# Second mixer of a decoder layer: gates from the unnormalised rows, context gates placed in the first stage, and scores of two heads side by side

## The chip, the cores and the metric

The kernel runs on 8 cores of one Trainium2 chip. Two cores share one of the four batch entries: each computes the attention and the mixer for all 512 rows of its entry and the experts for its own 256. The cores don't talk to each other. The metric is the device time of the slowest core in microseconds.

## The reference, cut to what matters

Per batch entry `x` and `ctx` are 512 x 256. The change touches the second of the three parts.

```python
x2 = x + attention(layernorm(x))                  # 16 heads of 16, relative position bias, projection
q, k, v = layernorm(x2), ctx, ctx                 # the second mixer
gate_in = concatenate((q, k, v), -1)              # 768 channels
ig = gate_in @ igate_kernel + igate_bias          # 4 heads
fg = gate_in @ fgate_kernel + fgate_bias
# per head of 64 channels:
log_f = log_sigmoid(fg);  cs = concat(0, cumsum(log_f))
log_d = where(tri, (cs - cs.T)[1:, 1:] + ig.T, neg)
m = max(log_d, -1);  d = exp(log_d - m)
c = q @ (k.T / sqrt(64)) * d
n = maximum(sum(c, -1), exp(-m))
h = c / (n + 1e-6) @ v
h = h * rsqrt(mean(h ** 2) + 1e-6) * (1 + rms_scale)
x3 = x2 + h                                       # all heads
# then: small attention over layernorm(x3), and 8 dense experts weighted by a softmax gate
```

The attention, projection and expert formulas are left out here; the change does not touch them.

## The kernel before

Five engine programs (`sync`, `gpsimd`, `scalar`, `tensor`, `vector`) are written out by hand, one instruction after the other. An engine issues in program order, and each wait is on a counting semaphore. `attention_part` gives the first stage and `mixing_part` the rest; each engine runs its attention program and then its mixing program.

**First stage.** TensorE starts with `keep_warm(WARM_UP)`, 8 products without a use, then the bias lines (L411), the turns of the first norm (L396), the q and k products in three rounded parts (L427), `stack_rows` (L466, eight products of 32 rows into four banks) and the value products (L439). GpSimd meanwhile writes constants: it rounds the weights (L267), clears `q_apart` (L275), runs `Shared.constants` (k_pad, eps, ones, pick, lin_v, lowest, m_line, upto, pick), and last waits for `gate_loads` (two loads) and adds the k and v parts of the gate weights (`gate_ctx`, L838). Then it adds the projection bias to `x` (L280) and copies `ctxT` into `k_pad` (L286), in which each head's 64 rows are surrounded by zeros. A loop over 64 units (16 heads, 4 row tiles) follows, two units a turn: scores (L479), bias and row maximum on VectorE (L650), shift on GpSimd (L291, which TensorE waits for), four turns on TensorE (L502), exponential on ScalarE (L336). Every 16 units a group of heads is multiplied with the values (L514). `last_group` makes the last products, turns and the projection (L533), and at its end `context_gates` (L448): eight products of 64 columns of the context with `gate_ctx` repeated 8 times.

**Second mixer.** VectorE adds the projection into `x2` (L804), takes statistics (L1425, L1413) and normalises (L1435); TensorE turns the four row tiles (`turn_rows`, L1168), ScalarE and VectorE copy them to `xnT`, `gate_products` (L1178) gives the gates. VectorE adds the context part (`z_ctx`, L1494, L1500) and takes the magnitude (L1504), ScalarE Exp and Ln, VectorE the log sigmoid (L1507). TensorE forms the cumulative sums (L1245, L1247) and turns r = ig - cs (L1252); VectorE scans the running maximum (L1516). `stabiliser(h)` (L1208, L1214) spreads that line over a bank, `decays(h)` (L1042) are four exponentials on ScalarE over tiles of 512, 384, 256 and 128 columns, `mask(h)` (L991) on GpSimd cuts the diagonal tiles, `scores(h, tiles)` (L1198) multiplies `k_pad` by `xnT` on all 128 rows, `weights(h)` (L1448) on VectorE multiplies both, `values(h)` (L1225) are ten products with 65 columns. Then `head_sums(h)` (L1454 to L1468, with `square(h)` of ScalarE, L1047, in the middle), `rms_factor(h)` (L1051, L1054), `scaled_rows(h)` (L998) on GpSimd, and `head_output(h)` (L1473, L1478) on VectorE; for head 2 that last step is GpSimd's (L1010 to L1017). VectorE's order of heads is weights 0, 1; sums 0; weights 2; output 0; sums 1; weights 3; output 1; sums 2, 3; output 3.

Between these steps, ScalarE rounds the 8 pieces of expert 0's weights (`split_first`, L1060) and VectorE takes their low halves (`split_low(0, k)`, L1484): six of them in the mixer's first 10 us, two just ahead of the maxima of the small attention. Experts' weights have three buffers; `load_expert(3)` waits for all eight low halves.

**After it.** TensorE multiplies weights together ("fold", L1276, L1282) and biases (L1286, L1290, one column each), runs five fillers, and turns the rows of the second norm (L1168 again). The small attention goes up to L1349, and the 64 steps of the experts (L1363, L1378) follow to the end.

## Time and profile before

| | us |
|---|---|
| median of two runs | 252.47 (247.28 and 257.65) |
| the profiled execution | 247.59 |
| its span, slowest core | 245.9 |
| TensorE busy | 234.6 (95%), 1718 products |
| VectorE busy | 178.3 (73%) |
| ScalarE busy | 165.1 (67%) |
| GpSimd busy | 75.0 (30%) |

The profile is of one execution and shows, for every instruction of every core, its start and its time. "Busy" is a share of the span; TensorE's products are pipelined, so 95% is not its peak rate. The chain of waits is followed back from the last instruction, at each step to what released it. `PEclk` is the granted clock of TensorE, 1.00 for full. A number after x is a count of instructions; an f32 product is two instructions on TensorE, a turn or a rounded product one.

### The profile page before, as it was taken

What the parts mean: (1) busy time and instruction counts of PE and PEld (TensorE: products, weight loads), DVE (VectorE), ACT (ScalarE), POOL (GpSimd) and SP (SyncE); (2) the same over time, 40 slices, a digit from 0 to 9 for tenths busy, and PEclk for the clock granted to TensorE, in tenths of its full rate; (3) what the DMA queues carried; (4) which work ended last, traced back from release to release, by engine and by line L of the source; (5) the groups of instructions that cost most, each with busy time, mean ns of one, the idle gap of its engine ahead of it and who ended that gap; (6) DMA issues with size and microseconds to landing.
All of it is one profiled execution on the core that took longest, in us unless ns stands there. A gap on an engine that the chain in (4) does not pass through costs nothing.

```text
span 245.9 us, 4780 instructions; the slowest of 8 cores (243.6 to 245.9 us)
## 1 busy us (share of the span) xinstructions
PE 234.6 (95%) x1718; PEld 197.7 (80%) x1718; DVE 178.3 (73%) x450; ACT 165.1 (67%) x331; POOL 75.0 (30%) x134
## 2 busy tenths in 40 slices
PE   6999899999999999999998999999999999999994
PEld 5666686675665869667987578999999999999994
DVE  1668896686674639778987756888887888878642
ACT  4546687695773715764434227979999999999761
POOL 6599898576674500033335000000000000000000
PEclk9999999999999999999997999999999999999999
DMA  6699877358300299900000180054546381000001
GB/s 125 202 183 252 239 165 187 102 160 202 103 4 0 88 341 285 301 13 0 4 0 0 51 291 3 1 200 145 187 157 221 123 293 49 3 0 4 0 0 45
DMA packets 9287, 29.07 MB, mean 118 GB/s; under 512 B 3960, under 2 KB 5376, under 8 KB 8240
## 3 DMA queue, kind: packets, MB, share of 16 engines
q1 hardware_dynamic: 9136, 28.56, 39.4%
q8 instruction: 14, 0.23, 0.4%
q10 hardware_dynamic: 128, 0.20, 0.2%
q14 instruction: 9, 0.07, 0.1%
HBM read 28.43 MB, written 0.33 MB: 117 GB/s over the span
## 4 chain that ended last, share of the span: by engine, by line
PE 80%; DVE 10%; ACT 4%; issue 3%; DMA 2%; SPq 0%; DVEq 0%; POOL 0%; ACTq 0%
PE ps L1363 19%; PE ps L1378 18%; PE ps L502 10%; PE ps L479 5%; PE ps L514 5%; PE ps L1198 2%; PE ps L1225 2%; PE ps L1300 2%; DMA x_in<-in_x 2%; PE ps L427 2%; PE ps L1343 2%; PE ps L542 2%; PE ps L533 1%; PE ps L439 1%; PE ps L1168 1%
## 5 line engine op out<-in xcount | busy, mean ns | idle before, releaser
L1363 PE MATMUL ps<-x_half,w_half 128*128 128x256 f32 x384 | 56.0, 282 | 0.5 <-ACT x_half L1129 0.5
L650 DVE CUSTOM_DVE_ANT_0 biased<-ps,strip 128x512 f32<-128x512 f32 x64 | 41.6, 689 | 16.4 <-PE ps L479 15.8
L1363 PEld LDWEIGHTS ps<-x_half,w_half 128*128 128x128 f32 x384 | 49.8, 188 | 0.7 <-ACT x_half L1129 0.7
L291 POOL TENSOR_SCALAR biased<-biased,row_max 128x512 f32<-128x512 f32 x64 | 43.6, 699 | 16.4 <-DVE row_max L650 16.3
L1378 PE MATMUL ps<-w_half,h_hi 128*128 128x256 f32 x256 | 48.4, 282 | 0.0
L1484 DVE TENSOR_TENSOR w_half<-w_raw,w_half 128x512 fp32r<-128x512 f32 x64 | 43.7, 688 | 0.9
L336 ACT ACTIVATE probs<-ps 128x1024 f32<-128x1024 f32 x32 | 32.4, 1027 | 17.6 <-PE ps L502 17.4
L1632 DVE TENSOR_TENSOR h_lo<-ctxT,h_hi 128x256 fp32r<-128x256 f32 x64 | 27.2, 425 | 19.4 <-ACT h_hi L1142 18.5
L1378 PEld LDWEIGHTS ps<-w_half,h_hi 128*128 128x128 f32 x256 | 39.2, 188 | 0.6 <-issue 0.3
L502 PEld LDWEIGHTS ps<-flip,biased 128*128 128x128 f32 x256 | 29.3, 141 | 10.7 <-POOL biased L291 6.4
L1139 ACT ACTIVATE ctxT<-ps,bias 128x256 f32<-128x256 f32 x64 | 30.5, 477 | 8.4 <-PE ps L1363 5.6
L1378 PE MATMUL ps<-w_half,h_lo 128*128 128x256 f32 x128 | 35.9, 281 | 0.0
L1152 ACT ACTIVATE w_half<-w_raw 128x512 fp32r<-128x512 f32 x56 | 35.5, 633 | 0.0
L502 PE MATMUL ps<-flip,biased 128*128 128x128 f32 x256 | 34.5, 274 | 0.5 <-ACT probs L336 0.5
L1142 ACT ACTIVATE h_hi<-ps,bias 128x256 fp32r<-128x256 f32 x64 | 30.1, 470 | 0.0
L1378 PEld LDWEIGHTS ps<-w_half,h_lo 128*128 128x128 f32 x128 | 24.1, 188 | 0.0
L479 PE MATMUL ps<-k_stack,q_apart 128*128 128x512 f32 x56 | 20.0, 437 | 0.4 <-DVE row_max L650 0.4
L991 POOL TENSOR_SCALAR_AFFINE_SELECT area<-area 128x128 f32<-128x128 f32 x16 | 4.8, 311 | 23.0 <-ACT area L1042 22.8
L514 PE MATMUL ps<-probs,values 128*32 128x512 f32 x96 | 11.5, 598 | 0.0
L1198 PE MATMUL ps<-m_xnT,k_pad 128*128 128x512 f32 (+3 forms) x32 | 10.0, 441 | 0.1
L1225 PEld LDWEIGHTS ps<-lin_v,area 128*128 128x128 f32 x80 | 9.4, 192 | 0.2
L1225 PE MATMUL ps<-lin_v,area 128*128 128x65 f32 x80 | 9.3, 273 | 0.0
(225 smaller groups left out, 311.4 us busy)
## 6 DMA issues: line engine op xcount, KB each, us to landing
w_raw<-in_w_exp SPq DMA_DIRECT2D x8, 2048.0 KB, 9.1
strip<-scratch_bias SPq DMA_DIRECT2D x16, 448.0 KB, 6.8
w_qkv<-in_w_qkv_t SPq DMA_DIRECT2D x1, 768.0 KB, 6.3
w_ffn<-in_w_ffn SPq DMA_DIRECT2D x1, 768.0 KB, 5.7
x_in<-in_x SPq DMA_DIRECT2D x4, 128.0 KB, 3.7
ctxT<-in_ctx_cols SPq DMA_DIRECT2D x1, 512.0 KB, 6.7
lin_v<-in_ctx_in SPq DMA_DIRECT2D x4, 128.0 KB, 3.5
w_key<-in_w_key SPq DMA_DIRECT2D x1, 257.0 KB
```

The costliest lines, as they stand in the source:

```text
L291: pool.tensor_scalar(biased[:, u % RING, :], biased[:, u % RING, :], -1.0, row_max[:, u % RING:u % RING + 1], ALU.mult, ALU.add).then_inc( ...
L336: act.activation(probs[:, h % PROB_HEADS:h % PROB_HEADS + 2, :, t * P:(t + 1) * P], ps[:, bank:bank + 2, :].rearrange("p a (k q) -> p a k ...
L479: pe.matmul(ps[:, SCORE_BANKS[u % len(SCORE_BANKS)], :], q_stack[rows_of, p, mine] if p == 0 else q_apart[:, p % 2, a, mine], k_stack[rows ...
L502: mm = pe.transpose(ps[:, TURN_BANKS[u % 4], k * P:(k + 1) * P], biased[:, u % RING, k * P:(k + 1) * P], flip[:])
L650: dve.tensor_tensor_reduce(out=biased[:, step % RING, :], in0=ps[:, SCORE_BANKS[step % len(SCORE_BANKS)], :], in1=strip[:, h % STRIPS, at: ...
L1139: act.activation(hidden[:, n % HR, :], ps[:, n % ZR, 0:OWN], ACT.Relu, bias=bias).then_inc(hid_done, 1)
L1142: act.activation(h_hi[:, n % HR, :], ps[:, n % ZR, 0:OWN], ACT.Relu, bias=bias).then_inc(hi_done, 1)
L1152: act.activation(w_half[:, e % 2, 0, i, at], w_raw[:, e % RAW, i, at], ACT.Copy).then_inc(w_hi_done, 1)
L1363: mm = pe.matmul(ps[:, n % ZR, 0:OWN], w_half[:, e % 2, wh, 0, c * HID + k * P:c * HID + (k + 1) * P], x_half[:, xh, c, :], start=(i == 0 ...
L1378: mm = pe.matmul(ps[:, 4 + 2 * (e % 2) + i, 0:CH], rhs[:, n % HR, i * P:(i + 1) * P], w_half[:, e % 2, wh, 1, k * CH:(k + 1) * CH], start= ...
L1484: dve.tensor_tensor(w_half[:, e % 2, 1, i, at], w_raw[:, e % RAW, i, at], w_half[:, e % 2, 0, i, at].bitcast(F32), ALU.subtract).then_inc( ...
L1632: dve.tensor_tensor(h_lo[:, n % HR, :], hidden[:, n % HR, :], h_hi[:, n % HR, :].bitcast(F32), ALU.subtract).then_inc(lo_done, 1)
```

## The change

- **Gates from `x2` as added up.** `turn_raw` turns each row tile of `x2` before it is normalised, ScalarE copies it to `xnT` (`copy_raw`), `gate_products` run on that, and VectorE applies the norm to the 8 gate columns: z = (products - mean * column sums) * std + context part. The column sums come from one product of ones with the summed gate weights (`gate_both`). The rows are turned for the scores afterwards, in two halves.
- **Context gates in four places**: row tile 0 behind the q and k products of the third part, tile 1 ahead of the first scores, tiles 2 and 3 at step 2 of the unit loop, with the column sums; VectorE reads them in two steps. GpSimd adds the gate weights ahead of its constants (`gate_sums_of`) and not behind them.
- **Scores of two heads side by side** (`pair_scores`): tiles 0, 1 and 3 of two heads use the 64 rows of each head in `ctxT`, straight after each other, into different banks. Tile 2, for which both heads use one bank, stays on `k_pad`.
- **Heads**: a new order on all engines; `head_output(0)` moves to GpSimd; one VectorE step in each `head_sums` goes (the small constant is added to the stabiliser by ScalarE once, and in the same instruction as the maximum).
- **Expert 0's weights**: two pieces are rounded in the mixer's beginning and six between the heads; the low halves are all taken in and behind the small attention.
- **Fillers**: 11 for 8 at the start, one more behind the bias lines, fewer in the mixer; the bias products behind the fold have 64 equal columns for one.

```diff
-        WARM_UP = 8
+        WARM_UP = 11
...
             pool.memset(q_apart[:].bitcast(F32), 0.0).then_inc(apart_zero, 1)
+            s.gate_sums_of(pool)
             s.constants(pool)
...
+            def context_gates(tiles, bank):
+                pe.wait_ge(s.ctx_loaded, 16)
+                pe.wait_ge(s.gate_w_done, 2)
...
             stack_rows(0)
             qk_products(2)
+            context_gates((0,), s.FIRST_CONTEXT_BANK)
             stack_rows(1)
             qk_products(3)
+            context_gates((1,), s.FIRST_CONTEXT_BANK)
...
+    def gate_sums_of(self, pool):
+        pool.memset(self.ones[:], 1.0).then_inc(self.ones_set, 1)
         pool.wait_ge(self.gate_loads, 32)
         pool.tensor_tensor(self.gate_ctx[:], self.gate_raw[:, 1], self.gate_raw[:, 2], ALU.add)
+        pool.tensor_tensor(self.gate_both[:], self.gate_raw[:, 0, 0], self.gate_raw[:, 0, 1], ALU.add)
...
# ScalarE
             decays(1)
-            for h in range(XH):
+            decays(2)
+            square(0)
+            rms_factor(0)
+            decays(3)
+            split_first(range(2, 4))
+            for h in range(1, XH):
                 square(h)
-                if h + 2 < XH:
-                    decays(h + 2)
                 rms_factor(h)
+                split_first(range(2 + 2 * h, min(4 + 2 * h, HT)))
...
# TensorE, the mixer
+            s.turn_raw(pe, 1)
+            gate_products(0)
+            s.turn_raw(pe, 2)
+            gate_products(1)
+            s.turn_raw(pe, 3)
+            gate_products(2)
+            gate_products(3)
+            turn_half(0, 0)
+            keep_warm(2)
+            turn_half(0, 1)
...
+            pair_scores(0, (0, 1))
             pe.wait_ge(m_scanned, 1)
             stabiliser(0)
...
+            stabiliser(2)
+            values(0)
+            pe.wait_ge(decay_exp, 2 * TT)
+            values(1)
+            stabiliser(3)
+            pair_scores(1, (0, 1, 3, 2))
+            values(2)
+            values(3)
...
# VectorE
             weights(0)
             weights(1)
             head_sums(0)
+            head_sums(1)
             weights(2)
-            head_output(0)
-            head_sums(1)
             weights(3)
             head_output(1)
...
             copy_values(1)
-            split_low(0, 6)
-            split_low(0, 7)
+            split_low(0, 0)
...
             for i in range(OT):
+                split_low(0, i + 1)
                 dve.wait_ge(s_ps, i + 1)
...
+                if i == 0:
+                    split_low(0, 5)
                 dve.wait_ge(x_hi_done, i + 1)
...
+            split_low(0, 6)
+            split_low(0, 7)
             for n in range(STEPS):
```

## Rows read from the trace of the kernel before

**Rows 1.** The page's first line: span and the range of the eight cores.
```profile
span 245.9 us, 4780 instructions; the slowest of 8 cores (243.6 to 245.9 us)
```

**Rows 2.** Chain of waits, core 0, 90 to 152 us: start us, us, what.
```profile
102.66 1.22 DVE m_line L1516
...
103.93 1.14 PE ps L1208 x2
...
111.39 2.16 PE ps L1198 x8
...
126.56 0.17 DVE factor L1473
...
138.08 1.28 DVE w_half L1484 x2
```

**Rows 3.** Windows, core 0: stretch, us, busy of five engines, granted clock, DMA share, GB/s.
```profile
130.00:132.00 2.00, 2.00 (x10) 1.79 (x10) 1.40 (x4) 0.98 (x5) 1.19 (x1) 0.50 0.00 0
```

**Rows 4.** Two TensorE lines: ns min/median/max, first to last start; core 0, then core 2.
```profile
L1168 PE MATMUL ps<-ident,m_xn x16: 272/374/476, 96.0 to 131.3; 128*128 128x128 f32 x16
L1363 PE MATMUL ps<-x_half,w_half x384: 277/281/383, 148.9 to 240.0; 128*128 128x256 f32 x192
...
L1168 PE MATMUL ps<-ident,m_xn x16: 272/273/330, 95.9 to 130.9; 128*128 128x128 f32 x16
L1363 PE MATMUL ps<-x_half,w_half x384: 276/281/388, 147.7 to 238.8; 128*128 128x256 f32 x192
```

**Rows 5.** Timeline, core 0: start us, us, engine, line, what, count, idle before.
```profile
126.19 0.95 PE L1286 MATMUL ps<-b_query,w_key 128*128 128x1 f32 x8
...
129.73 1.97 PE L1168 MATMUL ps<-ident,m_xn 128*128 128x128 f32 x8 [0.92 <-DVE m_xn L1435]
```

**Rows 6.** Timeline, core 0, GpSimd from the clearing of q_apart into the unit loop.
```profile
12.35 1.81 POOL L275 MEMSET q_apart<- 128x2048 f32 x1
...
22.13 2.14 POOL L286 COPY k_pad<-ctxT 64x1024 f32<-64x1024 f32 x2 [0.17 <-POOL x L280]
...
26.86 5.46 POOL L291 TENSOR_SCALAR biased<-biased,row_max 128x512 f32<-128x512 f32 x8 [1.09 <-DVE row_max L650]
```

**Rows 7.** Gate bias row, core 0: its issue in the timeline; KB and us to landing.
```profile
10.92 0.43 SPq L811 DMA_DIRECT2D gate_row<-in_gate_bias  x1
...
gate_row<-in_gate_bias SPq DMA_DIRECT2D x1, 4.0 KB, 6.1
```

**Rows 8.** The same on core 2: issue ns and time, us to landing.
```profile
L811 SPq DMA_DIRECT2D gate_row<-in_gate_bias x1: 432/432/432, 11.7 to 11.7; - x1
...
gate_row<-in_gate_bias SPq DMA_DIRECT2D x1, 4.0 KB, 6.8
```

**Rows 9.** Chain of waits, core 0, unit loop.
```profile
31.62 0.87 PE ps L502 x8
32.96 0.87 PE ps L502 x8
...
40.30 1.85 PE ps L514 x16
```

**Rows 10.** Timeline, core 0: products on 32, 64 and 128 rows.
```profile
15.46 0.74 PE L466 MATMUL ps<-qk_half,select 32*128 32x512 f32 x8
...
16.14 0.74 PE L427 MATMUL ps<-xT_half_high,qkv_high 128*128 128x512 f32 x2
...
20.51 0.51 PE L479 MATMUL ps<-k_stack,q_stack 64*128 64x512 f32 x2
...
29.55 0.73 PE L479 MATMUL ps<-k_stack,q_apart 128*128 128x512 f32 x2
```

**Rows 11.** Timeline, core 0: exponentials of a head, weights of a head, a removed step.
```profile
107.03 1.78 ACT L1042 ACTIVATE area<-ps,cols 128x512 f32<-128x512 f32 x4
...
113.59 1.69 DVE L1448 SCALAR_TENSOR_TENSOR area<-ps,area 128x512 f32<-128x512 f32 x4 [0.52 <-POOL area L991]
...
121.69 0.56 DVE L1460 TENSOR_SCALAR factor<-factor 128x4 f32<-128x4 f32 x1
```

**Rows 12.** Timeline, core 0: the four later pieces of expert 0's weights on ScalarE.
```profile
97.60 2.18 ACT L1060 ACTIVATE w_half<-w_raw 128x512 fp32r<-128x512 f32 x4
```

**Rows 13.** Timeline, core 0: low halves of x and the first expert products.
```profile
148.34 0.98 DVE L1597 TENSOR_TENSOR x_half<-ps,x_half 128x256 fp32r<-128x256 f32 x2 [0.28 <-ACT x_half L1129]
...
148.91 1.69 PE L1363 MATMUL ps<-x_half,w_half 128*128 128x256 f32 x12 [0.47 <-ACT x_half L1129]
```

More of the change, by code:

```diff
@@ L591, in tensor @@
             bias_lines()
+            keep_warm(1)
             turn_x()
@@ L654, in at_step @@
                         .then_inc(s.maxed, 1)
+                if step == CONTEXT_STEP:
+                    context_part(range(2, 4), s.CONTEXT_BANK, 3)
+                    dve.tensor_copy(s.gate_sums[:], ps[:, s.CONTEXT_BANK, s.MEAN_AT:s.MEAN_AT + GATES]).then_inc(s.zc_done, 1)
                 if step - FOLLOW in ot_step:
@@ L700, in vector, with context_part @@
             weights_low(2)
+            def context_part(tiles, bank, products):
+                mine = slice(tiles[0], tiles[-1] + 1)
+                dve.wait_ge(s.gate_loads, 32)
+                dve.wait_ge(s.zc_ps, products)
+                dve.tensor_tensor(s.z_ctx[:, mine], ps[:, bank, tiles[0] * GATE_COLS:(tiles[-1] + 1) * GATE_COLS]
+                                  .rearrange("p (t n) -> p t n", t=len(tiles))[:, :, 0:GATES],
+                                  s.gate_row[:].unsqueeze(1).to_broadcast([P, len(tiles), GATES]), ALU.add).then_inc(s.zc_done, 1)
             def copy_stacks(b):
@@ L805, in add_projected, with turn_raw @@
             .then_inc(self.x2_done, 1)
+    def turn_raw(self, pe, t):
+        pe.wait_ge(self.x2_done, t + 1)
+        if t >= 2:
+            pe.wait_ge(self.raw_done, t - 1)
+        for c in range(CT):
+            mm = pe.transpose(self.ps[:, self.RAW_BANKS[t % 2], (t // 2) * CH + c * P:(t // 2) * CH + (c + 1) * P],
+                              self.x2[:, t, c * P:(c + 1) * P], self.ident[:])
+        mm.then_inc(self.raw_ps, 1)
     def load_first(self, sp):
@@ L1188, in keep_warm, with pair_scores @@
                     pe.matmul(ps[:, bank, 0:P], ident[:], ones[:], start=True, stop=True)
-            def scores(h, tiles):
+            def pair_scores(pair, tiles):
                 for j in tiles:
-                    if h >= 2:
-                        pe.wait_ge(lin_weights, TT * (h - 1))
-                    if h >= 1 and j == 2:
-                        pe.wait_ge(lin_weights, TT * (h - 1) + j + 1)
-                    mm = pe.matmul(score_area(h, j), k_pad[:, h, j * P:(j + 1) * P],
-                                   xnT[:, h // 2, j * P:SEQ], start=True, stop=True)
-                    if j == 2:
-                        mm.then_inc(lin_ps, 1)
+                    if pair == 1:
+                        pe.wait_ge(lin_weights, TT + 1 if j == 0 else 2 * TT)
+                    for a in range(2):
+                        h, rows_of = 2 * pair + a, slice(XD * a, XD * a + XD)
+                        if j == 2:
+                            mm = pe.matmul(score_area(h, j), k_pad[:, h, j * P:(j + 1) * P], xnT[:, pair, j * P:SEQ],
+                                           start=True, stop=True)
+                        else:
+                            mm = pe.matmul(score_area(h, j), s.ctxT[rows_of, pair, j * P:(j + 1) * P],
+                                           xnT[rows_of, pair, j * P:SEQ], start=True, stop=True)
+                        if j in (0, 3) or (j == 2 and a == 1):
+                            mm.then_inc(lin_ps, 1)
             def stabiliser(h):
                 if h >= 2:
-                    pe.wait_ge(decay_exp, TT * h)
+                    pe.wait_ge(decay_exp, TT * (1 if h == 2 else 3))
                 if h == 0:
@@ L1259, in tensor @@
             mm.then_inc(m_cols_ps, 1)
-            scores(1, (0,))
+            pair_scores(0, (3,))
             stabiliser(1)
-            scores(1, (1, 3, 2))
+            pair_scores(0, (2,))
             pe.wait_ge(m_done, 1)
             pe.wait_ge(v_loaded, 16 * TT)
-            for h in range(XH):
-                values(h)
-                if h + 2 < XH:
-                    stabiliser(h + 2)
-                    scores(h + 2, (0, 1, 3, 2))
+            stabiliser(2)
[6 more added lines that the diff above has]
+            values(3)
             pe.wait_ge(ffn_loads, 16)
@@ L1429, in row_statistics, with normalise @@
                         aggregate(phase, t)
-            def normalise(phase, src):
-                for t in range(TT):
+            def normalise(phase, src, tiles=range(TT)):
+                for t in tiles:
                     if t % 2 == 0:
@@ L1508, in vector @@
                                      op0=ALU.min, op1=ALU.subtract).then_inc(gate_steps, 1)
-            split_low(0, 3)
+            for half in range(2):
+                copy_columns(0, half)
             cs = ps[:, GATE_BANK, 256:256 + TT * XH].rearrange("p (t h) -> p t h", t=TT)
@@ L1517, in vector @@
                                    ALU.max, ALU.max).then_inc(m_scanned, 1)
-            for k in range(4, 6):
-                split_low(0, k)
             dve.wait_ge(m_cols_ps, 1)
```

212 lines of the change are left out of this document (124 added, 88 removed).

## The prediction

> **What bounds the kernel now.** I read the per-core spans first, then the chain of waits, then the timeline around the places that the diff touches, and last the windows with the granted clock. The cores lie between 243.6 and 245.9 us and the slowest sets the time [rows 1]. The profiled execution took 247.59 us: a span of 245.9 and 1.7 around it. The median shown, 252.47, lies between two runs of 247.28 and 257.65; the profiled one agrees with the lower, and my sum is made against it. The chain of waits is 80% TensorE. It has four parts: the start (0 to 27 us), the first stage's unit loop (27 to 91), the second mixer with the small attention behind it (91 to 149), and the experts (149 to 240), a gapless train of products that the change does not touch. So only the start, the mixer and what hands over to the experts can move the time, and I cost those three.
>
> In the mixer the chain changes engine every microsecond. It passes the products of the gates, four short VectorE and ScalarE steps, the scan at 102.66, the first stabiliser product at 103.93, the exponentials, the values, and the last head's sums with their last product step at 126.56 [rows 2]. The row turns of the second norm start at 129.73 [rows 5].
>
> One thing differs between cores. On core 0 the granted clock is 0.50 (1.2 GHz) at 130 to 132 [rows 3]; core 2 keeps 2.4 GHz, and its turns take 273 ns in the median for 374 [rows 4]. From the first row turn to the first expert product core 0 needs 148.9 - 96.0 = 52.9 us and core 2 needs 147.7 - 95.9 = 51.8 [rows 4]: a low stretch costs about 1.1 us. What TensorE did before it fell was 12 one-column products, ten fillers and 0.92 us of nothing [rows 5].
>
> **The start: GpSimd now waits early.** `gate_sums_of` puts the wait for both gate loads, and two additions, ahead of all constants. Everything behind that wait in GpSimd's order follows later: the constants, the four additions into `x2`, the k_pad copies and the first shift of the unit loop, for which TensorE waits. On core 0 the clearing of `q_apart` ends at 12.35 + 1.81 = 14.16. The bias row of the gates is issued at 10.92 and lands 6.1 us later, at 17.0 [rows 6, 7]. Before, the wait came at 18.96 and cost nothing. Now GpSimd stands 2.8 us. Two additions of 0.22 bring it to 17.45. The rest of the work until the loop was 24.27 - 14.16 = 10.1 us, less 0.4 (the `ones` fill and the addition done already): 9.7, so it is free at 27.2. The first two shifts take 1.37 more, 28.6. TensorE turned the first pair from 27.24 on and would have wanted the second shift at about 27.7: 0.9 us late. It is not made up, since GpSimd shifts at 5.46 / 8 = 0.68 us a unit, 1.37 a pair [rows 6], and TensorE needs 1.34 a pair (31.62 to 32.96) [rows 9]. On core 2 the row lands at 11.7 + 6.8 = 18.5 [rows 8], 1.5 us later still, which gives up to +1.9; on a core where it lands near 16.3 the loss is about 0. The slowest of eight counts: I take **+1.1**, ends 0 and +1.9. The context products in four places wait for the same two additions, but the first of them stands at about 17.6, so it costs 0.4 on a path that GpSimd's lateness covers; the other places fall in the time in which TensorE waits for the shift. VectorE's three small steps (0.2 each) also lie there.
>
> The six more filler instructions (22 for 16) fit into the 0.90 us of nothing ahead of the bias lines; the two behind these add about 0.4 at the low rate. They may bring the full clock earlier. That is worth nothing behind the loop: core 2 had its first stacked rows 1.3 us before core 0 (14.18 for 15.46), yet the first row turns of the mixer start at 95.9 and 96.0 [rows 4].
>
> **The mixer up to the exponentials.** The context products (1.73 us) leave their place, but VectorE was behind them: its normalise began at 95.37. The first raw turn goes ahead of the last two projections (two turns, 0.22), so the last addition into `x2` moves from 94.37 to 94.6. Raw turn, ScalarE copy (0.39) and gate product (four instructions, 0.43) then alternate, and the last gate product ends at 96.7. The latency makes it 96.9 for VectorE. Four steps at 0.22 (minus mean, times std, plus context, magnitude) end at 97.75; before, the magnitude ended at 99.95. Exponential and logarithm, 0.22 each, end at 98.2, then VectorE still finishes a normalise and does its step by 98.6. The cumulative sums start at 98.7 for 100.71: 2.0 earlier. The scan starts 2.0 earlier too, at 100.7, and ends at 101.9.
>
> Behind the turns of r TensorE now has the scores of tiles 0 and 1 of two heads. One head's four tiles are 8 instructions in 2.16 us for 1,280 columns [rows 2]: 0.85 for 512 columns and 0.64 for 384. No row shows f32 products on half the rows. Two 64-row rounded products took 0.51 where two of 128 rows took 0.73, 0.22 less, one product's time [rows 10]; and sixteen f32 instructions in four column groups took 1.85 [rows 9] for 512 columns each, a quarter of what one after the other costs. So bounds are 1.5 (side by side) and 3.0 (one after the other); I take 1.5. Going from part rows to full rows costs something as well: eight 32-row products started at 15.46 and were two groups of 0.21, yet the next one started at 16.14, 0.25 late [rows 10]. The Trainium skill (TensorEngine Tiling, Key Properties) says that changing the tiling mode drains the engine; by that rule alone each change costs a pipeline's emptying, and the trace agrees. The change into the pair and the one out of it I take at 0.2 each, between nothing and the 0.25 of the row. The first stabiliser product starts at 100.6 + 1.5 + 0.4 = 102.5 for 103.93: 1.4 earlier.
>
> **The heads.** Exponentials of head 0 start at 103.7, the values of head 0 end near 108.7, those of head 1 near 110.9. VectorE loses a 0.56 step in every head (2.2 in all) and `head_output(0)` (1.0), GpSimd takes that (1.5) and has the room. But the order on ScalarE makes a new wait. `head_sums(1)` needs `square(1)`, which stands behind `decays(3)` and two weight splits; `decays(3)` needs `stabiliser(3)`, which TensorE issues after `values(1)`. So: stabiliser to 111.6, four exponentials 1.78 (113.4), two splits 1.2 (114.6; four took 2.18 [rows 12]), square 0.42 (115.0), reduction and product 0.6 (115.7) [rows 11]. VectorE stands from 112.3 to 115.1, and `weights(2)` waits behind it. TensorE has done its scores by 113.9 and stands 2.4 us. `weights(2)` and `(3)`, 1.69 each [rows 11], end at 119.1 (before 120.13). `head_output(1)` 1.0, `head_sums(2)` 1.6: 121.8. `square(3)` waits in the same way for the factor (0.55) and two splits (1.15): 124.0. Reduction, product, factor: 125.3 for 126.56. The mixer gives **-1.3**; without the detour over ScalarE it would be -3.
>
> **The hand-over.** Six low halves of expert 0's weights leave idle places at 97.8 to 105 and come between the small attention's steps; each is 0.69 on VectorE. Two stood on the chain already (138.08, 1.28) [rows 2]. Now one stands there and one ahead of the first maximum: 138.1 + 0.69 + 0.5 + 0.69 = 140.0 for 139.85, +0.15. The next four are covered by TensorE's turns and products. The one ahead of `x_lo` is not: the first low half moves from 148.34 to 148.8 and the second ends at 149.7, and the experts' fifth product wants it at 148.91 + 0.43 = 149.3 [rows 13]: +0.4. The last two end at 151.1; the output products want them at 152. Expert 3's load is released at 151 rather than 139.39, lands 9.1 us later at 160 and is first read near 173. **+0.55**. The 64-column bias products cost the same 0.11 an instruction as the one-column ones.
>
> **The clock.** Two new places have TensorE standing or at thin work: 97.5 to 100.6 (turns, short sums, two fillers) and 113.9 to 116.3. Both are more idle than the place before the fall at 129.7. I take it that the slowest core has two low stretches for its one, 1.1 each by [rows 4]: **+1.15**. Bounds: -1.15 (none at all) and +3.4 (low from the stall through the folds).
>
> **Sum**: 247.59 + 1.1 - 1.3 + 0.55 + 1.15 = **249.1 us**.
>
> **Rivals.** (1) The clock holds, the wide bias products cure the old fall and nothing new falls: 247.6 + 1.1 - 1.3 + 0.55 - 1.15 = 246.8; with an early gate load 245.7. For it: cores 2, 4, 5 and 6 kept the full clock through the mixer. It decides if the 2.4 us stall costs no clock. 27%; this is the side faster than before. (2) The clock, once low at 116, stays so through values and folds: the term is +3.4, 251.4. For it: at the start core 0 was busy with bias lines and turns from 6.65 us on and was at the low rate until 13. 17%. (3) The pairs do not run side by side: 1.5 more ahead of the first stabiliser, 250.6. Against it: [rows 9, 10]. 10%. (4) Several cores get the late gate load and a fall at 100 as well: over 252.5. 6%. My forecast has 40%, its own range 248 to 250.5.
>
> **Range and chances.** 245.7 to 251.9 holds the forecast, rivals 1, 2 and 3. A measurement of this kernel can tell about 2% from no change, which is 5 us. Faster by over 2% needs under 242.6; even the whole mixer gain of 3 without any loss gives 244.6: 4%. Slower by over 2% (252.5): rival 4 and the upper end of rival 2: 9%. Within 2%: 87%.
>
> **What would show it.** GpSimd idle at the gate addition at 14 to 17 us and its first shift after 26.5; the scan 2 us nearer to the first `x2` addition; the pair of scores in 1.5 us; VectorE idle some 2.5 us ahead of its second reduction, released by ScalarE's square; TensorE idle before the values of head 2; granted clock below 1 between 98 and 128. It is wrong if the gate loads land before 15, or if the low clock is absent on the slowest core.

## The result: 0.6% slower, with the chain rearranged

The changed kernel takes 248.87 us in the median of 14 runs. The kernel before, run beside it on the same chip, takes 247.96 (13 runs). The ratio is **1.0058, 95% interval 1.0036 to 1.008**: within 2%, and slower by a little, 1.4 us. In some executions two or more cores are held at a lower clock for a long stretch, whatever the kernel does; these and other slow ones are in the medians but in no ratio, and the kernel below that reads one half of the rows has no ratio, as three of its four executions are such. The profiled execution took 249.7 us with a span of 248.0, against 247.59 and 245.9 [rows 1].

The page of the changed kernel. The two rows of part 2 are tenths in 40 slices of 6.2 us; 5 in `PEclk` is half the clock:

```profile
span 248.0 us, 4831 instructions; the slowest of 8 cores (244.4 to 248.0 us)
...
PE   6979999999999999899799989999999999999995
...
PEclk9996899999999999999859999999999999999999
```

The clock is low in the fourth slice (19 to 25 us), a little in the fifth, and in the 20th and 21st (118 to 130 us). The table gives times of the traces, in us; each is of one execution. "Second norm" is its first row turn, "experts" the first product of expert 0.

| | before, core 0 | after, core 4 | after, core 1 | after, core 0 |
|---|---|---|---|---|
| first addition into x2 | 91.6 | 95.5 | 91.9 | 94.0 |
| from there to the second norm | 38.1 | 38.4 | 40.0 | 36.0 |
| from there to the experts | 19.2 | 17.8 | 17.8 | 18.1 |
| span | 245.9 | 248.0 | 246.6 | 244.4 |
| low clock: start (length) | 129.7 (3.4) | 19.9 (6.8), 122.3 (6.8) | 118.3 (10.2) | 19.3 (3.4) |

Slowest core against slowest core the difference is +3.9 to x2, +0.3 in the mixer, -1.4 from the second norm to the experts, -0.7 in the experts and behind them: 2.1 us. That last term has no part in the change, since cores of one and the same kernel differ by it (96.3 and 97.0 us from the first product of the experts to the end after the change, 96.6 to 97.0 before). After the change the clock falls at 18.5 to 19.9 us on cores 0, 4 and 7, and at 117 to 122 us on every core but core 0. It no longer falls at the second norm on any core; before, it did on cores 0, 1, 3 and 7.

**The start.** GpSimd's timeline on core 4 of the changed kernel, which answers to [rows 6]. The columns are start, duration, engine, line, operation, and in brackets the idle time and what ended it:

```profile
13.04 1.81 POOL L276 MEMSET q_apart<- 128x2048 f32 x1
14.78 0.21 POOL L879 MEMSET ones<- 128x128 f32 x1
17.37 0.22 POOL L882 TENSOR_TENSOR gate_ctx<-gate_raw 128x16 f32<-128x16 f32 x1 [2.38 <-DMA gate_row<-in_gate_bias]
17.55 0.20 POOL L884 TENSOR_TENSOR gate_both<-gate_raw 128x8 f32<-128x8 f32 x1
...
27.10 1.38 POOL L293 TENSOR_SCALAR biased<-biased,row_max 128x512 f32<-128x512 f32 x2
```

TensorE's timeline on the same core:

```profile
15.58 0.61 PE L429 MATMUL ps<-xT_half_low,qkv_high 128*128 128x512 f32 x2
17.90 0.63 PE L453 MATMUL ps<-gate_ctx,ctxT 128*128 128x64 f32 x4 [1.70 <-POOL gate_both L884]
18.46 0.74 PE L472 MATMUL ps<-qk_half,select 32*128 32x512 f32 x8
19.13 0.73 PE L429 MATMUL ps<-xT_half_high,qkv_high 128*128 128x512 f32 x2
19.70 0.91 PE L429 MATMUL ps<-xT_half_high,qkv_low 128*128 128x512 f32 x2
20.41 1.05 PE L429 MATMUL ps<-xT_half_low,qkv_high 128*128 128x512 f32 x2
```

GpSimd's wait of 2.38 us was forecast (2.8). TensorE's of 1.70 us was put at 0.4 and as covered; the last row's two instructions take 1.05 us where the first row's, of the same kind, took 0.61.

**The mixer.** TensorE on core 1 of the changed kernel (L1285 is a pair's scores, L1295 and L1301 the stabiliser, L1312 the values, L1368 the first fold):

```profile
100.67 1.77 PE L1285 MATMUL ps<-m_xnT,ctxT 64*128 64x512 f32 x8
102.38 1.12 PE L1295 MATMUL ps<-m_line,pick 128*128 128x512 f32 x2
...
106.60 4.58 PE L1312 MATMUL ps<-lin_v,area 128*128 128x65 f32 x40
...
113.55 1.13 PE L1282 MATMUL ps<-m_xnT,k_pad 128*128 128x256 f32 x4
116.27 7.27 PE L1312 MATMUL ps<-lin_v,area 128*128 128x65 f32 x40 [1.58 <-DVE area L1540]
123.33 3.72 PE L1368 MATMUL ps<-w_ffn 128*128 128x256 f32 x8
```

VectorE, and then ScalarE, on the same core around that wait:

```profile
112.53 0.56 DVE L1555 TENSOR_TENSOR factor<-factor 128x4 f32<-128x4 f32 x1
114.89 0.42 DVE L1557 TENSOR_REDUCE factor<-lin_sq 128x4 f32<-128x256 f32 x1 [1.81 <-ACT lin_sq L1109]
```

```profile
111.74 1.78 ACT L1104 ACTIVATE area<-ps,cols 128x512 f32<-128x512 f32 x4 [0.45 <-PE ps L1301]
113.39 1.16 ACT L1122 ACTIVATE w_half<-w_raw 128x512 fp32r<-128x512 f32 x2
114.44 0.42 ACT L1109 ACTIVATE lin_sq<-lin_out 128x256 f32<-128x256 f32 x1
```

The first score product starts at 100.67 and the stabiliser at 102.38. The square of head 1 (L1109) stands behind four exponentials and two splits, VectorE waits 1.81 us for it and TensorE then 1.58. Behind that wait the 40 instructions (20 products) of the values take 7.27 us, where those of heads 0 and 1 took 4.58. The fold takes 3.72, and 1.95 at full clock (below).

### The profile page after: what moved, and what is told of

The parts are those of the page before. It is cut to its first block, busy times and chain, and to the rows that moved or that the text cites. A ratio compares the mean times of both kernels' runs of the same rounds, so it can differ in the third digit from the quotient of the medians.

```text
span 248.0 us, 4831 instructions; the slowest of 8 cores (244.4 to 248.0 us)
## 1 busy us (share of the span) xinstructions
PE 235.6 (95%) x1730; PEld 198.9 (80%) x1730; DVE 176.9 (71%) x446; ACT 167.0 (67%) x336; POOL 76.2 (31%) x138
## 4 chain that ended last, share of the span: by engine, by line
PE 82%; ACT 4%; issue 3%; DVE 3%; DMA 3%; POOL 2%; SPq 1%; DVEq 0%; ACTq 0%; POOLq 0%
PE ps L1455 19%; PE ps L1470 18%; PE ps L510 10%; PE ps L485 5%; PE ps L1312 5%; PE ps L524 4%; DMA w_qkv<-in_w_qkv_t 3%; PE ps L441 2%; PE ps L1435 2%; PE ps L1392 2%; PE ps L552 2%; PE ps L543 1%; PE ps L1368 1%; PE ps L472 1%; PE ps L453 1%
## 5 line engine op out<-in xcount | busy, mean ns | idle before, releaser
L293 POOL TENSOR_SCALAR biased<-biased,row_max 128x512 f32<-128x512 f32 x64 | 43.4, 697 | 17.8 <-DVE row_max L661 17.5
L1727 DVE TENSOR_TENSOR h_lo<-ctxT,h_hi 128x256 fp32r<-128x256 f32 x64 | 27.2, 425 | 17.8 <-ACT h_hi L1221 16.9
L1470 PE MATMUL ps<-w_half,h_lo 128*128 128x256 f32 x128 | 35.7, 279 | 0.0
L1312 PEld LDWEIGHTS ps<-lin_v,area 128*128 128x128 f32 x80 | 11.4, 228 | 2.1 <-issue 2.0
L1312 PE MATMUL ps<-lin_v,area 128*128 128x65 f32 x80 | 11.6, 313 | 1.6 <-DVE area L1540 1.6
L485 PEld LDWEIGHTS ps<-k_stack,q_apart 128*128 128x128 f32 x56 | 8.4, 190 | 0.9 <-DVE row_max L661 0.9
```

Of the source, the lines that this page charges most:

```text
L293: pool.tensor_scalar(biased[:, u % RING, :], biased[:, u % RING, :], -1.0, row_max[:, u % RING:u % RING + 1], ALU.mult, ALU.add).then_inc( ...
L485: pe.matmul(ps[:, SCORE_BANKS[u % len(SCORE_BANKS)], :], q_stack[rows_of, p, mine] if p == 0 else q_apart[:, p % 2, a, mine], k_stack[rows ...
L1312: mm = pe.matmul(ps[:, OUT_BANKS[h], t * (XD + 1):(t + 1) * (XD + 1)], decay[:, h, DECAY_AT[j] + (t - j) * P:DECAY_AT[j] + (t - j + 1) * P ...
L1470: mm = pe.matmul(ps[:, 4 + 2 * (e % 2) + i, 0:CH], rhs[:, n % HR, i * P:(i + 1) * P], w_half[:, e % 2, wh, 1, k * CH:(k + 1) * CH], start= ...
```

## The experiments

Two causes were suspected: **A**, the early wait for the gate rows at the start, and **B**, ScalarE's order at the end of the mixer. The rivals were that each wait costs by itself and not through the clock, that the wait only moves, and that thin work and not the wait brings the clock down. "x2" is the first addition into it; "the mixer" is the time from there to the first turn of the second norm. Each ratio is against the kernel before, run beside it. "Falls" are counted in one profiled execution; of the other executions only the mean clock of each core is known. The kernels ran on three chips, so that ratios compare better than times: on one the first four (front undone, order, both, wait kept), on a second the narrow bias products, the scores in another order, GpSimd alone early, and the last version, on a third the remaining three.

### The front undone

```diff
-            s.gate_sums_of(pool)
             s.constants(pool)
+            s.gate_sums_of(pool)
...
-                        context_gates((2, 3), s.CONTEXT_BANK)
+                        context_gates((0, 1, 2, 3), s.CONTEXT_BANK)
...
-            context_gates((0,), s.FIRST_CONTEXT_BANK)
-            context_gates((1,), s.FIRST_CONTEXT_BANK)
```

> The changed kernel, but GpSimd adds up the gate weights behind its constants again and all four context gates stand at one place, step 2 of the first stage's loop, so that nothing in the front waits for the gate rows. Theory A (the early wait for gate rows costs the start: GpSimd's shifts begin at 26.3 to 27.1 us, TensorE stands 1.1 to 1.7 us at the context gates, and on three cores the clock falls at 18.5 to 19.9 us): x2 is there at 90.5 to 91.8 us as in the kernel before instead of 91.6 to 95.5, no fall of the clock before 30 us, and the time goes down by 1.5 to 2.5 us, to about 0.992 of the changed kernel. The low clock at 117 to 122 us stays. Rival B (the front's delay is hidden, and what x2add shows is the fillers and the split gates' own work): x2add stays at 92 or later, time within 0.5 us of the changed kernel.

Measured: 1.0043 (1.0008 to 1.0079), no gain that shows; the time is where rival B had it. Yet x2 comes at 91.1 to 92.2 us on seven cores, and no core falls at 18.5 to 19.9. Cores 0, 5 and 6 have no low stretch at all and span 241.6 to 242.8 us. The other five still fall in the mixer, and core 2 also at 27.0, behind 0.98 us of idle time and the eight thin gate products (16 instructions) that now stand together; it needs 247.8 and sets the time. So theory A held for the falls at 18.5 to 19.9 and missed the new one and the total: with five cores hit by the other cause, curing this one leaves the slowest core where it was.

### ScalarE's order changed

```diff
             rms_factor(0)
+            square(1)
             decays(3)
-            split_first(range(2, 4))
-            for h in range(1, XH):
+            rms_factor(1)
+            split_first(range(2, 6))
+            for h in range(2, XH):
```

> The changed kernel with ScalarE's queue in another order at the mixer's end: the square of head 1 ahead of the last head's decays, then head 1's factor, then four splits. VectorE then has head 1's sum of squares about 3.5 us earlier. Theory A (VectorE's wait for that square starves TensorE, and after it the clock is low for 6.8 to 10.2 us through the values of heads 2 and 3 and the first fold): TensorE's wait of 1.58 us before the values goes down to under 0.5, the low stretch is gone or not over 3.4 us, and the distance from x2 to the first turn of the second norm goes down from 38.3 to 40.0 us to about 36; time down by 2 to 3 us. Rival B (the stall only moves to the last decays, which come 1.8 us later, so the values of head 3 wait instead): stall and low stretch stay, 1 to 2 us later; time within 1 us of the changed kernel. Rival C (the clock falls for the thin work of the head sums, not for the stall): stall gone, low stretch still there, time down by under 1 us.

Measured: 0.9894 (0.9833 to 0.9956). No core falls in the mixer. TensorE on core 1 of this kernel:

```profile
114.02 1.13 PE L1284 MATMUL ps<-m_xnT,k_pad 128*128 128x256 f32 x4
114.99 4.69 PE L1314 MATMUL ps<-lin_v,area 128*128 128x65 f32 x40
119.52 1.95 PE L1370 MATMUL ps<-w_ffn 128*128 128x256 f32 x8
```

The values follow the scores with no wait. The mixer takes 34.2 us on all eight cores, for 36.0 with the wait at full clock and 38.3 to 40.0 with the wait and the low clock. So the mixer is shorter than expected (36): both the wait (1.8) and the clock behind it (2.3 to 4.0) were on the path. Rivals B and C fall. Three cores still fall at 18.5 to 19.2 us.

### Both edits

> Both of the edits before together. Theory A (two causes, apart from each other in place, so their worths add): 3.5 to 5 us under the changed kernel, 244 to 245.5 us, and 2 to 3 us under the kernel before (ratio to before 0.988 to 0.992). If only the front counts: 246.5 to 247.5, level with before. If only the mixer's order counts: 246 to 247.

Measured: 243.99 us, 0.985 (0.9782 to 0.9917), so both kernels are beaten. No core has a low stretch before 239 us, and the spans lie between 240.0 and 242.0. The falls are rare now but not gone: in the two slowest of the other five executions (245.54 and 246.09) one core shows a mean clock of 0.986 and a span of 243.8 and 244.3. Against the changed kernel the front alone is worth 0.15% by the ratios, the order alone 1.6%, both 2.1%. The intervals are too wide to say if the worths add; what the traces show is that the slowest of eight cores sets the time, so that the front's cure stays hidden while five cores fall in the mixer.

### The wait kept, TensorE kept busy in it

```diff
             pair_scores(1, (0, 1, 3, 2))
+            pe.wait_ge(rows_done, 1)
+            keep_warm(8, OUT_BANKS[2])
             values(2)
```

> The changed kernel with eight products of 512 columns, whose results nobody reads, put before the values of head 2, behind the transposed rows they need; the order of ScalarE is unchanged, so VectorE's wait stays. This tells the stall from the clock that it brings: the work of eight such products is about 1.7 us at full clock, as long as TensorE's idle time there of 1.58 us. Theory A (the clock is what costs): VectorE's wait of 1.8 us stays, the low stretch at 117 to 122 us is gone, the 40 products of the values take 4.6 us instead of 7.0 and the first fold 1.95 instead of 3.1; time down by 2 to 3 us. Rival B (the stall itself costs, and products at low clock lie under VectorE's chain): the time stays within 0.7 us although the clock is full.

(The products are 128 columns wide, not 512; as 16 instructions they take 1.95 us.) The order of ScalarE is that of the change. TensorE on core 1, then its windows:

```profile
114.34 1.13 PE L1282 MATMUL ps<-m_xnT,k_pad 128*128 128x256 f32 x4
115.31 1.95 PE L1271 MATMUL ps<-ones,ident 128*128 128x128 f32 x16
117.09 4.78 PE L1312 MATMUL ps<-lin_v,area 128*128 128x65 f32 x40
121.71 1.95 PE L1370 MATMUL ps<-w_ffn 128*128 128x256 f32 x8
```

```profile
core 1: us, PE busy (x) PEld busy (x) DVE busy (x) ACT busy (x) POOL busy (x), PEclk, DMA share, GB/s
117.00:124.00 7.00, 7.00 (x54) 6.64 (x53) 5.94 (x22) 3.15 (x8) 2.09 (x4) 1.00 0.02 4
```

The same stretch on core 1 of the changed kernel:

```profile
117.00:124.00 7.00, 7.00 (x39) 6.91 (x39) 4.58 (x17) 2.08 (x6) 0.68 (x1) 0.59 0.01 2
```

VectorE's wait stays, the clock is 1.00 for 0.59, and the mixer takes 36.0 us on all cores. Two causes that always came together are parted here: 1.8 us for the wait, 2.3 to 4.0 for the clock, which answers to what TensorE did and not to ScalarE's order. Rival B falls. The ratio is 0.9988 (0.9947 to 1.0029), less than expected, because three cores still fall at the start and one of them sets the time.

### The bias products narrow again, and wide in the kernel before

On the kernel with both edits, `REPEAT_ONE = 64` became 1:

> The front-and-order kernel (the experiment with both edits), but with the six bias products of the folds one column wide again, as in the kernel before, instead of 64. In the kernel before, the clock fell at 129.0 to 130.1 us on four of eight cores, right behind such one-column products, ten fillers and 0.9 us of nothing; it has not fallen there in any core of any kernel since the change. Theory A (the wide products keep the clock): with one column the low stretch of 3.4 us comes back at the second norm's turns (about 125.5 us here) on three to five cores, and these need 19.2 us instead of 18.05 from the first of those turns to the first expert product; time up by 1.0 to 1.2 us. Rival B (the clock stays up because the stretch before is now denser, the values and folds without a gap): no low stretch, 18.05 us on all cores, time within 0.3 us.

Measured: 0.9866 (0.984 to 0.9892). The kernel of the next section, with wide products and on the same chip, has 0.9861, so no difference in time shows. In the profiled execution one core of eight fell (core 7, at 127.5), and it alone took 19.3 us from the second norm to the experts. By that alone rival B would be right. But in the five other executions 8 of 20 records of cores 0 to 3 show a mean clock of 0.992 or 0.993, as one stretch of 3.4 us gives, for 2 of 20 (0.993 and 0.986) in that kernel with wide products. Where these stretches lie is not known, but they speak for theory A at its lower end. (Cores 4 to 7 are left out: on this chip they also show stretches of 4.5 to 5.9 us at a clock of 0.81 in the experts, from 176 us on.) The converse is stronger:

```diff
-                    mm = pe.matmul(ps[:, FOLD_QK_BANKS[0], CH + 1 + c:CH + 2 + c], w_key[:, m, c * P:(c + 1) * P],
-                                   b_query[:, m:m + 1], start=(m == 0), stop=(m == CT - 1))
+                    mm = pe.matmul(ps[:, FOLD_QK_BANKS[0], CH + 2 + 64 * c:CH + 66 + 64 * c], w_key[:, m, c * P:(c + 1) * P],
+                                   b_query[:, m:m + 1].to_broadcast([P, 64]), start=(m == 0), stop=(m == CT - 1))
```

> The kernel before, with one part of the change alone: the six bias products of the folds 64 columns wide instead of one. In the kernel before, four of eight cores fall to the low clock at 129.0 to 130.1 us, right behind them. Theory A (the wide products keep the clock there): no core falls at 129 to 130, 18.05 us on all cores from the second norm's first turn to the first expert product; time down by 0.5 to 1.2 us. Rival B (the fall depends on the gaps of the whole stretch before, which the change made denser): two to five cores still fall there, time within 0.4 us.

Measured: 0.9951 (0.9928 to 0.9975), 1.2 us faster than the kernel before, with no fall at 129 to 130 on any of eight cores and 18.1 us from the second norm to the experts on all of them. TensorE on core 1:

```profile
125.88 1.00 PE L1286 MATMUL ps<-b_query,w_key 128*128 128x64 f32 x8
126.71 0.61 PE L1290 MATMUL ps<-bq_bk,ones 128*128 128x64 f32 x4
127.16 1.33 PE L1188 MATMUL ps<-ones,ident 128*128 128x128 f32 x10
129.41 1.48 PE L1168 MATMUL ps<-ident,m_xn 128*128 128x128 f32 x8 [0.92 <-DVE m_xn L1435]
```

The idle time ahead of the turns is the same 0.92 us as in [rows 5], and the same row turns keep the full clock. So these few columns cure the old fall by themselves. If the denser mixer helps as well, one core of eight against four is all that speaks for it.

### The scores of a pair: in another order, and on one half of the rows

On the kernel with both edits, tiles 0 and 1 of head 0 first and then those of head 1:

> The front-and-order kernel, with the first four scores of the first pair in another order: both tiles of head 0, then both of head 1, so that the upper and the lower 64 rows are used one after the other and only the middle two of the four can lie side by side. Theory A (the pair runs side by side on the two halves of the rows): the eight instructions take 2.3 to 2.7 us instead of 1.5, the first stabiliser product starts 0.8 to 1.2 us later, and as the chain runs through it the time goes up by 0.8 to 1.2 us. Rival B (they take 1.5 us for another reason, say the half of the rows alone makes each cheap): stabiliser at the same distance, time within 0.3 us.

Measured: 0.9861 (0.9832 to 0.9891), no difference. The scores take 1.77 or 1.78 us; here on core 0 of the kernel with both edits, and then with this order:

```profile
101.61 1.77 PE L1283 MATMUL ps<-m_xnT,ctxT 64*128 64x512 f32 x8
103.31 1.13 PE L1293 MATMUL ps<-m_line,pick 128*128 128x512 f32 x2
```

```profile
100.26 1.78 PE L1275 MATMUL ps<-m_xnT,ctxT 64*128 64x512 f32 x8
101.97 1.12 PE L1302 MATMUL ps<-m_line,pick 128*128 128x512 f32 x2
```

Both theories missed something: A said that only neighbours lie side by side, B that 64 rows are cheap by themselves. The next kernel tells them apart:

```diff
-                            mm = pe.matmul(score_area(h, j), s.ctxT[rows_of, pair, j * P:(j + 1) * P],
-                                           xnT[rows_of, pair, j * P:SEQ], start=True, stop=True)
+                            half = slice(0, XD) if pair == 0 else rows_of
+                            mm = pe.matmul(score_area(h, j), s.ctxT[half, pair, j * P:(j + 1) * P],
+                                           xnT[half, pair, j * P:SEQ], start=True, stop=True)
```

> The front-and-order kernel, but for the first pair both heads' 64-row scores of tiles 0, 1 and 3 read the rows 0 to 63, so head 1's scores of these tiles are those of head 0. The work is the same in size, but nothing can lie side by side. The order of the four scores made no difference (1.78 us for the eight instructions either way, in four pairs that start together), so either the halves of the rows run side by side whatever the order, or a product on 64 rows is cheap by itself. Theory A (side by side, with instructions of the one half going ahead of those of the other): the eight take 3.2 to 3.5 us, the first stabiliser product comes 1.5 us later after the scan, 5.6 us from the scan's start to the first weights instead of 4.1, and the time goes up by 1.3 to 1.7 us. Rival B (64 rows are cheap): 1.78 us again, time within 0.3 us.

TensorE on core 1 of it:

```profile
100.21 3.27 PE L1284 MATMUL ps<-m_xnT,ctxT 64*128 64x512 f32 x8
103.41 1.12 PE L1294 MATMUL ps<-m_line,pick 128*128 128x512 f32 x2
```

3.27 us for 1.78: a product on 64 rows costs about as much as one on 128 (3.27 us for 1,792 columns here, 2.16 for 1,280 in [rows 2]), and the halves do run side by side. From the scan to the first weights it is 5.6 us for 4.1, and the mixer takes 35.7 us for 34.2. In the kernel with the other order both products of head 0 are issued first, and its eight instructions still start in four pairs, one of each half: instructions of one half go ahead of waiting ones of the other. The Trainium skill (TensorEngine Tiling (Array Packing), Key Properties) says that different tiles of the array can execute products in parallel; the trace agrees, with 1.78 us for the eight instructions on two halves and 3.27 on one.

### The two halves of the front apart

On the kernel with both edits, GpSimd alone adds the gate weights early again; TensorE's gates stay in the loop:

> The front-and-order kernel, but GpSimd adds up the gate weights ahead of its constants, as in the change, with its wait for the gate rows; all context gates stay at step 2 of the loop, so that TensorE has no wait ahead of its stacks. It parts the two halves of the front. Theory A (two things: GpSimd's lateness costs a steady amount, TensorE's stand at the first context gates brings the falls at 18.5 to 19.9 us): GpSimd stands 1.6 to 2.4 us, its first shift comes at 26.3 to 27.1 instead of 24.8 to 26; x2 is there 0.3 to 1 us later than with the gate adds behind the constants, no core falls at 18.5 to 19.9; time up by 0.3 to 1 us. Rival B (the lateness makes TensorE stand at 26 us and the clock fall there instead): low stretches from 26 to 28 us on some cores, time up by 2 to 3.

GpSimd on core 1:

```profile
16.98 0.30 POOL L878 TENSOR_TENSOR gate_ctx<-gate_raw 128x16 f32<-128x16 f32 x1 [1.68 <-DMA gate_row<-in_gate_bias]
...
26.84 2.72 POOL L293 TENSOR_SCALAR biased<-biased,row_max 128x512 f32<-128x512 f32 x4
```

Measured: x2 at 92.2 to 92.9 us on all cores, and no fall at the start. With both edits only, five cores had it at 91.3 to 92.0 and three at 92.3 to 92.8. The mean over the cores is 92.5 for 91.9, and 91.8 in the kernel with the scores in another order: 0.6 to 0.8 us for GpSimd's lateness. The ratio is 0.9895 (0.9858 to 0.9931), for 0.9861 of that other kernel on the same chip; the intervals overlap. So theory A held on the cores, and in the time nothing shows.

Then TensorE's wait filled instead of removed, on the kernel with only ScalarE's order changed:

```diff
             qk_products(2)
+            for _ in range(10):
+                pe.matmul(ps[:, s.FIRST_CONTEXT_BANK, 256:256 + P], ident[:], flip[:], start=True, stop=True)
             context_gates((0,), s.FIRST_CONTEXT_BANK)
```

> The changed kernel with the square of head 1 moved ahead (as in the order experiment), and ten products of 128 columns that nobody reads, 1.1 us in all, put where TensorE stands 1.1 to 1.7 us before the first context gates. GpSimd still adds up the gate weights early and is late. Theory A (the stand brings the falls of the clock at 18.5 to 19.9 us): no fall there on any core; x2 is there at 92.2 to 92.9 us on all cores as in the kernel where only GpSimd is early, instead of up to 96.3; time about 0.989 to 0.991 of the kernel before, 1 to 2 us under the order experiment's slowest runs. Rival B (the falls come from the thin 64-column products and the stacks on 32 rows around, not from the stand): two to four cores still fall at 18.5 to 20.

Measured: no core of eight falls at the start, where three did in each of three kernels without it. In four further executions of each, 1 of 32 records of a core shows a mean clock of 0.993 or less, for 9 of 32 in the kernel with only the order changed. Ratio 0.9893 (0.9873 to 0.9913). The ten products are 20 instructions and took 2.39 us, not 1.1, so they delay the gates a little and x2 comes at 92.5 to 93.7. TensorE on core 0:

```profile
15.91 2.39 PE L610 MATMUL ps<-flip,ident 128*128 128x128 f32 x20
18.14 0.56 PE L453 MATMUL ps<-gate_ctx,ctxT 128*128 128x64 f32 x4
18.63 0.74 PE L472 MATMUL ps<-qk_half,select 32*128 32x512 f32 x8
```

TensorE's idle time is what the fall hangs on; the 64-column gates and the stacks on 32 rows are unchanged. Its length bears this out: in the three kernels with that wait the nine cores that fell had stood 1.36 to 2.68 us, the fifteen others 0 to 1.54.

### A version that beats both

On the kernel with both edits:

```diff
-            for h in range(2, XH):
-                square(h)
-                rms_factor(h)
-                split_first(range(2 + 2 * h, min(4 + 2 * h, HT)))
+            square(2)
+            rms_factor(2)
+            square(3)
+            rms_factor(3)
+            split_first(range(6, 8))
```

> The front-and-order kernel, with the last two of ScalarE's weight splits moved behind the square and the factor of head 3. In that kernel VectorE stands 0.83 us for the square of head 3 and 0.60 for its factor. The splits took 1.15 us of ScalarE ahead of that square; the square can now start when head 3's rows are copied, about 0.8 us earlier. If the chain through VectorE's head sums sets the start of the second norm, the first turns of that norm come 0.7 to 0.9 us nearer to x2 (33.3 to 33.5 us for 34.25), and the time goes down by as much, unless the fold's copies on ScalarE, now about 0.3 us later, take it back (then within 0.3 us). Clock full on all cores either way.

Measured: **243.76 us, 0.9801 (0.9772 to 0.983)**. VectorE on core 1 of the kernel with both edits, and then of this one:

```profile
120.99 0.42 DVE L1555 TENSOR_REDUCE factor<-lin_sq 128x4 f32<-128x256 f32 x1 [0.83 <-ACT lin_sq L1105]
121.44 0.37 DVE L1557 TENSOR_TENSOR factor<-factor 128x4 f32<-128x4 f32 x1
122.42 0.16 DVE L1563 TENSOR_TENSOR factor<-factor 128x4 f32<-128x4 f32 x1 [0.60 <-ACT factor L1112]
```

```profile
120.52 0.41 DVE L1556 TENSOR_REDUCE factor<-lin_sq 128x4 f32<-128x256 f32 x1
120.96 0.49 DVE L1558 TENSOR_TENSOR factor<-factor 128x4 f32<-128x4 f32 x1
122.05 0.20 DVE L1564 TENSOR_TENSOR factor<-factor 128x4 f32<-128x4 f32 x1 [0.60 <-ACT factor L1112]
```

The wait of 0.83 us is gone and the mixer takes 33.5 us on every core, 4.6 under the kernel before and 0.75 under the kernel with both edits. The fold's copies took nothing back. The ratio of the kernel with both edits, 0.985 on another chip, has an interval that overlaps; that of the kernel with the scores in another order, 0.9861 (0.9832 to 0.9891) on this chip, doesn't. The clock was not full on all cores as expected: cores 4 to 7 have one or two stretches of 4.9 us at 0.81, behind 175 us.

## Why the forecast came out as it did

The forecast was 249.1 us, the sum 1.5 us above the profiled run of before. Measured were 248.87, and +0.9 us between the medians, +1.4 by the ratio, +2.1 between the profiled runs. The shown median of before, 252.47, was two runs far apart. Against it 249.1 reads as 1.3% faster, and the kernel is 0.6% slower; the later median, 247.96, agrees with the profiled execution that the sum was made against.

That the total lies so near is luck in good part. On the slowest cores of the two traces the terms came out so, forecast first: the start +1.1 and +3.9; the mixer at full clock -1.3 and -2.1; the low clock in the mixer and at the second norm +1.15 and +1.2; the hand-over +0.55 and -0.3; the experts nothing and -0.7. An unforecast fall of the clock at the start was paid for by three terms that came out lower.

- **The context products "on a path that GpSimd's lateness covers".** This step failed. The forecast gave them 0.4 us and no weight. TensorE stands 1.1 to 1.7 us there, and behind this wait the clock falls on three of eight cores, for 3.4 or 6.8 us. x2 then comes at 94.0 to 95.5 us instead of 91.6 to 92.4, and the core at 95.5 is the one that sets the time. The forecast looked for falls in the mixer only.
- **GpSimd's early wait, +1.1.** Held but for its size: waits of 1.6 to 2.4 us, first shift at 26.3 to 27.1, and 0.6 to 0.8 us at x2 when it stands alone. (The forecast's upper end, +1.9, doesn't follow from its rows: 0.9 and 1.5 are 2.4.)
- **The fillers' "full clock earlier, worth nothing".** All eight cores had it by 8.0 us; before, they first had it at 4.9 to 14.1, and two fell again at 8.3 and 9.5. What this is worth is not shown. In the fastest version one core got the full clock only at 14.9 and had x2 at 94.2, the others at 91.0 to 91.8. In the kernel before with wide bias products, cores with it at 4.8 to 6.2 us had x2 at 89.8 to 91.3, those at 13.7 to 14.2 at 91.5 to 91.7. But in the kernel before core 2 had it at 5.9 and x2 at 91.55, core 0 at 13.7 and x2 at 91.62. And with the front undone and no fall x2 still comes 0.6 us later than before in the mean (91.9 for 91.3). The context products, which now stand in the unit loop ahead of x2, are the likely reason; no run takes them alone.
- **The scan 2.0 earlier, the exponentials 1.4.** Measured from x2: 8.9 us for 11.05 to the scan (2.1), exponentials 1.8 earlier. The pair side by side was right: 1.7 us to the stabiliser for an estimate of 1.5 + 0.2.
- **The wait through ScalarE.** Its place, its releaser and the chain of four exponentials, two splits and a square were right. VectorE stood 1.81 us for 2.8, TensorE 1.58 for 2.4. At full clock the mixer gave -2.1 for -1.3.
- **The hand-over, +0.55.** Failed: the second norm to the experts is 18.1 us before and 17.8 to 18.1 after, where neither falls. The second maximum comes later, but its exponentials do not: on core 2 of before and of the kernel with both edits they start 12.2 us behind the first turn. The first low half of x starts 0.2 us later, and the twelve products over it take 1.70 us for 1.68.
- **The clock, "two low stretches for one, 1.1 each".** The net of this term came out right on the slowest core (+2.3 in the mixer, -1.1 for the old fall that is gone), but not by its parts. There was one stretch in the mixer and not two, of 6.8 or 10.2 us and not 3.4; it lasted through the values and the fold, as rival 2 had it, and cost 2.3 to 4.0; the old fall was cured by the wide bias products, as rival 1 had it. What it cost for its length was right, 1.1 us for 3.4, 2.3 for 6.8, 4.0 for 10.2; the length was mis-sized.

## What to carry to other kernels

Where an in-order engine gets a new wait, ask what TensorE does meanwhile: here 1.58 us of idle time in the mixer cost 1.8 by itself and 2.3 to 4.0 through the clock behind it, and a few unread products, or a square moved ahead of four exponentials, took the latter back (the square both). When the slowest of eight cores sets the time and two causes hit several cores each, curing one may show little; read each cause off the cores that the other spared, and count how often a core falls over several executions. Where a helper's work on one engine's queue (weight splits) is not due yet, let it stand behind whatever another engine is waiting for.

## What the runs showed of the hardware

- The granted clock fell from 2.4 to 1.2 GHz behind idle times of TensorE of 0.92 to 2.68 us (0.92 in [rows 5], 1.58 ahead of the values, 1.36 to 2.68 at the start), on some cores and not on others that stood as long: a core that stood 1.54 us at the start and one that stood 1.16 ahead of the unit loop kept it. It stayed low for 3.4, 6.8 or 10.2 us although TensorE was then busy without a gap (7.00 of 7.00 us in the row above, clock 0.59, with 65-column products). Eight unread products in the gap kept it at full speed on all cores.
- Behind the same 0.92 us of idle time the clock fell on four of eight cores with six one-column products (12 instructions) ahead of it, and on none with 64-column ones.
- f32 products on 64 rows: 3.27 us for eight instructions on one half of the rows, 1.78 with the other half in use, in whatever order the two halves' instructions were issued.
